# Native fp32 products in place of split ones in the fill of a cross-attention and FFN kernel

**Profiler page.** One profiled execution on the slowest core, in us unless ns is written; L12 is line 12 of the kernel. 1 busy time (PEld: TensorE's weight loads), 2 busy tenths in 40 slices (PEclk: granted clock), 3 DMA queues, 4 the chain that ended last, 5 costly groups with the idle time before them and its releaser, 6 DMA issues.

```text
span 261.3 us, 6284 instructions
## 1 busy us (share of the span) xinstructions
PE 237.5 (91%) x2388; PEld 221.3 (85%) x2388; DVE 190.8 (73%) x369; ACT 150.0 (57%) x294; POOL 133.6 (51%) x222
## 2 busy tenths in 40 slices
PE   6889799879777999999999999999799899999990
PEld 6789699878677999999999999899698799999980
DVE  5587779979956775779795979597869848653516
ACT  3664558448637656775767575656456455435430
POOL 6516596596793568356945395538435515020000
PEclk9999999999979999999999999999999999999998
DMA  6698328415412330233033312331100010010111
GB/s 194 193 333 227 92 68 240 108 38 143 109 37 72 92 104 23 76 90 98 27 107 97 92 35 64 94 80 54 42 3 4 2 43 0 3 41 0 44 40 40
DMA packets 22410, 21.24 MB, mean 81 GB/s; under 512 B 3046, under 2 KB 22118, under 8 KB 22374
## 3 DMA queue, kind: packets, MB, share of 16 engines
q1 hardware_dynamic: 22329, 20.82, 27.9%
q10 hardware_dynamic: 51, 0.01, 0.0%
HBM read 7.47 MB, written 2.10 MB: 37 GB/s over the span
## 4 chain that ended last, share of the span: by engine, by line
PE 69%; DVE 17%; DMA 3%; issue 3%; ACT 3%; SPq 3%; POOL 1%; POOLq 0%; DVEq 0%; ACTq 0%
PE p_y L941 18%; PE p_mm L830 5%; PE p_g L830 5%; PE p_g L831 5%; PE p_g L832 5%; PE p_mm L831 4%; PE p_mm L832 4%; PE p_s L873 4%; PE p_st L902 4%; DVE row_max L716 3%; DVE qk_rest L758 2%; PE p_t L839 2%; SPq L348 2%; PE p_o L1052 2%; DMA Q<-parts 2%
## 5 line engine op out<-in xcount | busy, mean ns | idle before, releaser
L941 PE MATMUL p_y<-w_proj_raw,h_act 128*128 128x256 f32 x240 | 58.8, 384 | 0.0
L423 POOL TENSOR_TENSOR prob<-prob 128x512 f16<-128x512 f32 x32 | 37.4, 1170 | 39.8 <-ACT prob L503 39.8
L716 DVE TENSOR_REDUCE row_max<-p_s 128x4 f32<-128x512 f32 x52 | 35.6, 684 | 30.2 <-PE p_s L873 28.0
L941 PEld LDWEIGHTS p_y<-w_proj_raw,h_act 128*128 128x128 f32 x240 | 43.2, 190 | 4.6
L503 ACT ACTIVATE prob<-p_st 128x512 f32<-128x512 f32 x64 | 38.1, 596 | 14.2 <-PE p_st L902 9.9
L830 PE MATMUL p_g<-x_hi,w_fc_hi 128*128 128x256 f32 x128 | 39.3, 307 | 0.0
L831 PE MATMUL p_g<-x_lo,w_fc_hi 128*128 128x256 f32 x128 | 36.1, 282 | 0.0
L832 PE MATMUL p_g<-x_hi,w_fc_lo 128*128 128x256 f32 x128 | 36.1, 282 | 0.0
L543 ACT ACTIVATE h_act<-p_g 128x512 f32<-128x512 f32 x32 | 19.1, 596 | 29.1 <-PE p_g L832 29.1
L787 DVE TENSOR_TENSOR prob<-prob 128x512 f16<-128x512 f32 x32 | 28.3, 883 | 0.0
L830 PEld LDWEIGHTS p_g<-x_hi,w_fc_hi 128*128 128x128 f32 x128 | 24.3, 190 | 0.3
(11 more groups left out here) (132 smaller groups left out, 624.2 us busy)
## 6 DMA issues: line engine op xcount, KB each, us to landing
K<-parts SPq DMA_DIRECT2D x42, 128.0 KB, 2.4
Q<-parts SPq DMA_DIRECT2D x42, 128.0 KB, 2.4
ctx_raw<-ctx_t SPq DMA_DIRECT2D x8, 256.0 KB, 2.7
out<-X SPq DMA_DIRECT2D x7, 256.0 KB, 2.2
X<-x SPq DMA_DIRECT2D x1, 1024.0 KB, 8.2
w_fc_raw<-wfc_t SPq DMA_DIRECT2D x1, 1024.0 KB, 11.3
w_proj_raw<-wproj_t SPq DMA_DIRECT2D x1, 1024.0 KB, 6.3
X<-x SPq DMA_DIRECT2D x2, 256.0 KB, 3.7
```

What stands on the lines that cost most here:

```text
L423: nc.gpsimd.tensor_tensor(prob_lo[:, i % PB, :], prob[:, i % PB, :], prob_hi[:, i % PB, :], ALU.subtract).then_inc(plo_pool_done, 1)
L716: nc.vector.tensor_reduce(row_max[:, n % 3, HQ * q:HQ * (q + 1)], scores(i), AX.X, ALU.max).then_inc(max_done, 1)
L941: return nc.tensor.matmul(y_bank(g, k), h_act[:, buf, j, S * k:S * (k + 1)], W_raw["proj"][:, 2 * i + j, :], start=2 * i + j == 0 and (k = ...
```

**Starting point.**

| what | us |
|---|---|
| profiled execution | 263.1 |
| its span | 261.3 |
| PE busy | 237.5 |
| DVE busy | 190.8 |
| ACT busy | 150.0 |
| POOL busy | 133.6 |
| VectorE, `lo` of W_fc, four slices, in 20 to 85 us | 3.3 (mean 818 ns) |
| VectorE, `lo` of Q's input, four, in 20 to 85 us | 2.7 (mean 681 ns) |
| SyncE, issue of one `Q<-parts` transfer in the chain | 0.56 to 0.62 |

**Task.**

```python
# x, ctx: (16, 128, 256); 16 heads of 16; FFN width 1024; all fp32
Q = layernorm(x) @ w_q.T + b_q;  K = ctx @ w_k.T + b_k;  V = ctx @ w_v.T + b_v
attn = softmax(Q K^T / 4) per head
x = x + (attn V) @ w_o.T + b_o
h = square(relu(layernorm(x) @ W_fc.T))            # FFN1
y = h @ W_proj.T                                   # FFN2
# 5 steps of a leaky integrate-and-fire count on y, hard threshold 1.0
x = x + spikes / 5
```

**Change tried.** Groups are counted from 0 in the code. Q of groups 1 to 3, K and V of groups 1 and 2, the output product of the first four images and FFN1 of group 0 become one native fp32 matmul per tile, 52 tiles of 128x256 in all; their `hi` copies go (or become the plain copy out of PSUM, into space of `y_in` and `spikes`), and their `lo` subtractions go. W_o and W_fc are split at u = 15 and 18 to 21 and no longer at u = -2 and 0 to 3. Q of group 1 moves one step earlier, Q and V of groups 2 and Q of group 3 two, and with them their transfers; the loads of ctx for groups 2 and 3 move four steps later. The raw weights get space of their own. 32 small matmuls are put ahead of the wait for the first row maxima.

```diff
-    WARM_UP, WARM = 56, 8
+    WARM_UP, WARM, WARM_ROWS = 56, 8, 32
...
-    LEAD_NORM, LEAD_XT, LEAD_V = [0, -5, -4], [0, -5, -4], [0, 2]
-    LEAD_QK, LEAD_V_C = [[0, 0], [0, 1]], [-2, 2]
+    LEAD_NORM, LEAD_XT, LEAD_V = [0, -5, -4], [0, -5, -3], [0, 2, 2]
+    LEAD_CTX, LEAD_XB = [0, -4, -4], [-3, -3] + [1] * (G - 2)
+    LEAD_QK, LEAD_V_C = [[0, 1, 2, 2], [0, 1]], [-2, 2, 2]
...
-    T_FC, T_PROJ = 0, 1
+    T_FC, T_PROJ, T_SPLIT_O = 18, 1, 15
...
+    NATIVE_OUT = 2 * GB
+
+    def native(kind, g):
+
+        return 1 <= g < (4, 3)[kind]
+
+    def splits(kind, g):
+
+        return sum(not native(kind, i) for i in range(g + 1))
...
-        q_space = Q[:, QKB - 1, :, :].rearrange("p h t -> p (h t)").bitcast(F32)
...
+        W_raw = {n: sb(f"w_{n}_raw", [P, c, w], F32)[:, :, :] for n, c, w in w_sizes}
+        xt_raw = x2_raw = y_in[:, :, :].rearrange("p k d -> p (k d)").rearrange("p (c t) -> p c t", c=C)
+        att_raw = spikes[:, 0, :].rearrange("p (c s) -> p c s", c=C)
...
-                    copy(xt_hi[:, :, :], p_t[:, :].rearrange("p (c t) -> p c t", c=C)).then_inc(xt_hi_done, 1)
+                    copy(xt_raw if native(0, g) else xt_hi[:, :, :], p_t[:, :].rearrange("p (c t) -> p c t", c=C)).then_inc(xt_hi_done, 1)
...
+                    if i == 0:
+                        warm(WARM_ROWS)
                     if q == 0:
                         pe.wait_ge(mrow_in, 16 * (n + 1))
...
                         for m in range(C):
                             cols = slice(P * m, P * (m + 1))
                             for c in range(C):
+                                if native(kind, g):
+                                    last = nc.tensor.matmul(p_qk(kind, g, m), W_raw[name][:, c, cols],
+                                                            (xt_raw, ctx_raw[:, :, :])[kind][:, c, :], start=c == 0, stop=c == C - 1)
+                                    continue
                                 last = product(p_qk(kind, g, m),
                                                (W_hi[name][:, c, cols], W_lo[name][:, c, cols]),
                                                (src[0][:, c, :], src[1][:, c, :]), c == 0, c == C - 1)
...
-                    t_reader = (xt_lo_done, g + 1)
+                    t_reader = (xt_hi_done, g + 1) if native(0, g) else (xt_lo_done, splits(0, g))
```

More of the change, by code:

```diff
@@ L186, in xattn_ffn_program @@
         w_sizes = [("k", C, D), ("q", C, D), ("v", C, D), ("o", C, D), ("fc", C, F), ("proj", FC, D)]
-        q_space = Q[:, QKB - 1, :, :].rearrange("p h t -> p (h t)").bitcast(F32)
-        W_raw = {n: q_space[:, C * D * i:C * D * (i + 1)].rearrange("p (c w) -> p c w", c=C)
-                 for i, (n, c, w) in enumerate(w_sizes[0:4])}
-        W_raw.update({n: sb(f"w_{n}_raw", [P, c, w], F32)[:, :, :] for n, c, w in w_sizes[4:]})
+        W_raw = {n: sb(f"w_{n}_raw", [P, c, w], F32)[:, :, :] for n, c, w in w_sizes}
+        xt_raw = x2_raw = y_in[:, :, :].rearrange("p k d -> p (k d)").rearrange("p (c t) -> p c t", c=C)
+        att_raw = spikes[:, 0, :].rearrange("p (c s) -> p c s", c=C)
         W_hi = {n: sb(f"w_{n}_hi", [P, c, w], F32R) for n, c, w in w_sizes[0:5]}
@@ L294, in load_ctx @@
             def load_ctx(g):
-                if g:
-                    sp.wait_ge(ctx_hi_done, g)
-                    sp.wait_ge(ctx_lo_done, g)
+                if g and native(1, g - 1):
+                    sp.wait_ge(qk_done[1], g)
+                    sp.wait_ge(v_done, g)
+                elif g:
+                    sp.wait_ge(ctx_hi_done, splits(1, g - 1))
+                    sp.wait_ge(ctx_lo_done, splits(1, g - 1))
                 sp.dma_start(ctx_raw[:, :, :], ctx_t[:, GT * g:GT * (g + 1)].rearrange("(c p) t -> p c t", p=P))\
@@ L331, in _ @@
                     if g:
[L332 to L337, removed]
                         if g >= QKB:
@@ L350, in _ @@
                                         .then_inc(stacked[kind], 16)
-                g = group_at(u, T_CTX + 2)
+                g = lead_at(u, T_CTX + 2, LEAD_CTX)
                 if g and g + 1 < G:
@@ L438, in _ @@
                 g = group_at(u, T_CTX + 1)
-                if g is not None and g != 1:
-                    pool.wait_ge(ctx_hi_done, g + 1)
+                if g is not None and not native(1, g):
+                    pool.wait_ge(ctx_hi_done, splits(1, g))
                     if g:
@@ L453, in _ @@
                                             V[:, g % VB, :, :, DH:2 * DH], ALU.subtract).then_inc(v_c, 1)
-                g = group_at(u, T_XB)
+                g = lead_at(u, T_XB, LEAD_XB)
                 if g is not None:
@@ L533, in _ @@
                         act.wait_ge(o_done, n)
-                    copy(att_hi[:, :, :], p_t[:, 0:D].rearrange("p (c s) -> p c s", c=C)).then_inc(ot_hi, 1)
+                    copy(att_raw if n < NATIVE_OUT else att_hi[:, :, :],
+                         p_t[:, 0:D].rearrange("p (c s) -> p c s", c=C)).then_inc(ot_hi, 1)
                 for j in range(FI):
@@ L544, in _ @@
                 g = group_at(u, T_CTX)
-                if g:
+                if g and not native(1, g):
                     act.wait_ge(ctx_in, 16 * (g + 1))
@@ L578, in _ @@
                         act.wait_ge(g_done, FI * g)
-                    copy(x2_hi[:, :, :], p_t[:, :].rearrange("p (c t) -> p c t", c=C)).then_inc(xt2_hi, 1)
+                    else:
+                        act.wait_ge(qk_done[0], FILL_GROUPS)
+                    copy(x2_hi[:, :, :] if g else x2_raw, p_t[:, :].rearrange("p (c t) -> p c t", c=C)).then_inc(xt2_hi, 1)
                 g = lead_at(u, T_XT, LEAD_XT)
@@ L610, in _ @@
                         normalise(xn2[:, k, :], 1, GB * g + k, xn2_done)
-                if u == T_WO:
+                if u == T_SPLIT_O:
                     split_hi("o", 0)
@@ L724, in _ @@
                 n = batch_at(u, T_OT + 1)
-                if n is not None:
+                if n is not None and n >= NATIVE_OUT:
                     dve.wait_ge(ot_hi, n + 1)
@@ L736, in _ @@
                                             V[:, g % VB, :, :, 0:DH], ALU.subtract).then_inc(v_r, 1)
[L737 to L742, removed]
                 if u == T_WO + 4:
@@ L773, in _ @@
                 g = lead_at(u, T_XT + 1, LEAD_XT)
-                if g is not None:
+                if g is not None and not native(0, g):
                     dve.wait_ge(xt_hi_done, g + 1)
@@ L778, in _ @@
                 g = group_at(u, T_XT2 + 1)
-                if g is not None:
+                if g:
                     dve.wait_ge(xt2_hi, g + 1)
@@ L813, in _ @@
                                           bias_v[:, :].unsqueeze(2).to_broadcast([P, C, P])).then_inc(bias_wide_done, 1)
-                if u == T_WO + 1:
+                if u == T_SPLIT_O + 1:
                     split_lo("o", 0)
@@ L913, in _ @@
                         if g == 0 and i == 0:
+                            pe.wait_ge(w_in["fc"], 16)
+                            pe.wait_ge(max_done, FILL)
+                        if g == 1 and i == 0:
                             pe.wait_ge(w_lo_done["fc"], W_SLICES)
-                            pe.wait_ge(max_done, FILL)
                         if i == 0:
-                            pe.wait_ge(xt2_lo, g + 1)
+                            pe.wait_ge(*((xt2_lo, g) if g else (xt2_hi, 1)))
                         if FI * g + i:
@@ L922, in _ @@
                             for c in range(C):
+                                if g == 0:
+                                    last = nc.tensor.matmul(p_g[:, j, :], W_raw["fc"][:, c, cols], x2_raw[:, c, :],
+                                                            start=c == 0, stop=c == C - 1)
+                                    continue
                                 last = product(p_g[:, j, :], (W_hi["fc"][:, c, cols], W_lo["fc"][:, c, cols]),
@@ L961, in _ @@
                             pe.wait_ge(w_lo_done[name], 1)
-                        pe.wait_ge((xt_lo_done, ctx_lo_done)[kind], g + 1)
+                        if native(kind, g):
+                            pe.wait_ge(w_in[name], 16)
+                            pe.wait_ge(*((xt_hi_done, g + 1), (ctx_in, 16 * (g + 1)))[kind])
+                        else:
+                            pe.wait_ge((xt_lo_done, ctx_lo_done)[kind], splits(kind, g))
                         src = ((xt_hi, xt_lo), (ctx_hi, ctx_lo))[kind]
@@ L986, in _ @@
                         for c in range(C):
+                            if native(1, g):
+                                last = nc.tensor.matmul(p_mm[:, D * k:D * (k + 1)], ctx_raw[:, c, toks], W_raw["v"][:, c, :],
+                                                        start=c == 0, stop=c == C - 1)
+                                continue
                             last = product(p_mm[:, D * k:D * (k + 1)], (ctx_hi[:, c, toks], ctx_lo[:, c, toks]),
@@ L997, in _ @@
                     last.then_inc(ot_done, 1)
-                    t_reader = (ot_lo, n + 1)
```

(11 more changed lines are left out.)

**After the run.** The kernel now needs 2.5% more time.

The changed kernel took 268.17 us (median of 11 runs, 266.12 to 269.82); the kernel before, run beside it, 262.89 us (10 runs, 259.55 to 265.89). The ratio is 1.0254, 95% interval 1.0201 to 1.0306: slower by 2.5%. Each ratio here compares only those runs that lie within 1.5% of the fastest of their kernel, so it is not the quotient of the two medians. The profiled execution after took 267.75 us, its span is 266.0 us (261.3 before).

What follows compares the result with a forecast made beforehand. TensorE's fixed order of products in the fill was taken to bound it, through matmuls and waits for late operands. About 8.5 to 9 us removed against 4 us added made 4.5 to 5 us less: 260.0 us, range 256.0 to 264.5.

Steps and rivals of the forecast that it cites:

- The sum: Over the whole kernel: waits and clock returned, about 8.5 to 9 us, against 4 us of longer products; 4.5 to 5 us less.
- The native products: On TensorE: 52 products at 0.07 to 0.08 us more each, about 4 us, most where TensorE has no slack.
- The 32 small matmuls: Ahead of the first row maxima: they fill a wait for a transfer and should cost nothing.
- The 3.5 us for Q's transfers: TensorE's longest waits, for transfers of Q's parts in groups 2 and 3: nearly all of 3.5 us comes back.
- The 1.4 us of the row-maximum transpose for the subtraction of Q's input: TensorE's wait for that subtraction in the fill: its 1.4 us go with the subtraction.
- The half clock behind the transfer's wait: Granted clock of 0.83 over 70 to 80 us, 1.7 us of full clock: most should return without the gap.
- The 1.3 us for the rest of Q or K: TensorE's wait in the fill: most of 1.3 us goes with VectorE's relief.
- The 0.6 us at the head: At the head: one subtraction on the chain goes, about 0.6 us.
- The way to the other side: W_fc's split, 3.3 us of VectorE, paid in full where FFN1 has begun; only half the waits return: about 268 us.

Runs made afterwards that it cites:

- GpSimd's work cut: Changed kernel with bias additions of groups 0 to 2 and the low part of group 3's context made for 16 columns only: 266.58 us, ratio to before 1.0176.

**Why the prediction was wrong.**

The forecast was 260.0 us, in a range of 256.0 to 264.5; measured were 268.17 us against 262.89 for the kernel before, 2.5% slower. (260.0 was 4.5 to 5 us off the 265.0 us of two runs; ten runs gave 262.89.) The main cause: the waits did not come back as time. The forecast had 6 to 7 us of waits and 1.7 us of clock returning to TensorE in the fill, against 4 us of longer products. These are TensorE's rows from 20 us to the exponential of quarter 25, of the 64 quarters of images counted from 0 (length, busy, matmuls, clock, DMA share, GB/s), first before and then after:

```profile
20.00:102.24 82.24, 72.94 (x836) 0.98 0.39 106
20.00:107.25 87.25, 77.88 (x817) 0.98 0.38 100
```

Idle time was 9.3 us before and 9.4 us after. Busy time grew by 4.9 us, with one stretch at half clock in either, and that is the loss of 5.0 us at quarter 25: the longer native products, about 3.4 us, and the 32 small matmuls, 1.7 us, account for it. (Counted from the first matmul on, work grew by 5.9 us and idle time fell from 11.4 to 10.6 us. That fall lies ahead of 20 us, where traces of kernels that are alike up to there differ by as much, 1.0 to 2.0 us; the 0.8 us of work beyond the 3.4 and 1.7 are not accounted for.) Idle time was 8.4 us with the native products alone in the old order, 10.7 with the new order alone, without native products, small matmuls and the transpose moved ahead of quarter 0, and 8.4 with native products and the new order but neither of these two edits at the head, each in one trace. So the native products gave 0.9 us of the 6 to 7 back, and the reordering, which was to bring the 3.5 us of the transfers, added nothing to it.

Point by point:

- **The sum.** Its terms, 3.5, 1.4, 1.3 and 0.6 us of waits and 1.7 us of clock, make 8.5 us at most, and not 8.5 to 9.

- **The native products, forecast as 4 us on TensorE.** Right in mechanism and nearly in size. Four products take 1.78 us in place of 1.49, and in a trace without a half-clock stretch the 52 products came to 3.4 us more than their split counterparts.

- **The 32 small matmuls, forecast to fill a wait and cost nothing.** Wrong. Without them the kernel took 265.43 us, ratio to before 1.0103 in place of 1.0254, and quarter 25 came 1.9 us earlier. The change also moves a transpose ahead of the first quarter; it holds TensorE until 30.70 us, past the transfer whose wait the small matmuls were to fill. With that transpose alone put back the kernel took 266.56 us, and quarter 25 came 2.1 us earlier; with both undone 264.98 us, and 2.4 us. So the two are mostly one loss, and I had read each edit by itself.

- **The 3.5 us for Q's transfers, forecast to come back.** The step that failed most. The wait did vanish, but others took its place. One is 1.9 us for the exponential of quarter 11. ScalarE's timeline after (start us, us, engine, line, what, in brackets the idle time before it):

```profile
60.77 0.60 ACT L510 ACTIVATE prob<-p_st 128x512 f32<-128x512 f32 x1
62.75 0.63 ACT L489 ACTIVATE parts<-qk_rest 128x512 bf16<-128x512 f32 x1 [1.39 <-DVE qk_rest L762]
63.29 0.82 ACT L573 ACTIVATE parts<-p_mm,bias_qk 128x256 bf16<-128x256 f32 x2
64.00 1.08 ACT L497 ACTIVATE xn<-X,shift,rstd 128x256 f32<-128x256 f32 x2
64.98 0.59 ACT L510 ACTIVATE prob<-p_st 128x512 f32<-128x512 f32 x1
```

and that of the kernel before:

```profile
57.28 0.60 ACT L503 ACTIVATE prob<-p_st 128x512 f32<-128x512 f32 x1
58.98 0.84 ACT L565 ACTIVATE parts<-p_mm,bias_qk 128x256 bf16<-128x256 f32 x2 [1.10 <-PE p_mm L832]
59.71 1.09 ACT L490 ACTIVATE xn<-X,shift,rstd 128x256 f32<-128x256 f32 x2
60.70 0.59 ACT L503 ACTIVATE prob<-p_st 128x512 f32<-128x512 f32 x1
```

  With Q two steps earlier, the copy of its second part, which has to wait for VectorE, stands in ScalarE's queue ahead of the exponential: 4.2 us from one exponential to the next, 3.4 before. This wait appears with the new order also where all products stay split (2.0 us) and not where the native products run in the old order; there 2.4 us of the transfer's wait remain instead. Moving Q thus exchanged one wait for another.

- **The 1.4 us of the row-maximum transpose for the subtraction of Q's input, forecast to go.** 0.4 us is left of it, but the same transposes now wait 1.6 us for GpSimd's split of the row maxima, and 0.5 us for nothing that the profile shows. GpSimd's timeline after:

```profile
71.27 0.22 POOL L401 TENSOR_SCALAR var_eps<-mean_var 128x2 f32<-128x2 f32 x1 [1.97 <-DVE mean_var L798]
...
77.50 1.04 POOL L430 TENSOR_TENSOR prob<-prob 128x512 f16<-128x512 f32 x1
78.51 0.73 POOL L439 TENSOR_SCALAR m_rest<-row_max 128x16 f32<-128x16 f32 x1
...
80.31 0.22 POOL L443 TENSOR_TENSOR m_parts<-m_rest,m_parts 128x16 bf16<-128x16 f32 x1
```

  From 71.27 to 80.53 us GpSimd works through this line without a wait: two normalisations, two subtractions on exponentials, the moved bias addition (1.27 us) and the split. Before, the same line without the addition ended at 75.11 us, and TensorE, which had waited for a transfer until 73.51 us, came to it only at 78.24. So this wait stood hidden behind the transfer's. The addition is not its main part: with 1.0 us taken out of it, its other columns left out, and also with the additions at their old steps, the line took 8.6 us in place of 9.3, but TensorE came to its end 0.4 us sooner, counted from the line's start, and the wait was still 1.4 us.

- **The half clock behind the transfer's wait, forecast to go.** Wrong: the granted clock is 0.83 over 10 us before and after. After, it follows the 1.6 us for the split row maxima and lies on FFN1, of which four products then took 2.72 us. I had put the fall of the clock down to one wait. The changed kernel has three waits of 1.6 to 1.9 us in the fill, and its clock fell behind the last of them alone. Without the small matmuls the same three waits stand there and it fell at 65.2 us, behind the wait for the exponential; with GpSimd's work cut it fell behind none. What decides between them is not shown.

- **The 1.3 us for the rest of Q or K, forecast mostly to go with VectorE's relief.** Unchanged, 1.3 us in every trace: at that step VectorE's result hangs on TensorE's own product just ahead of it. In the kernel before, that product ends at 81.96 us, a row maximum (0.66 us) and the rest itself (0.89 us) follow on VectorE, and TensorE goes on at 83.70.

- **The 0.6 us at the head, forecast to go.** Nothing of it arrived. The subtraction went, and Q of group 1 started at 19.06 us in place of 20.97, but the transfer of the first row maxima, which set the start of quarter 0 before, was issued at 26.69 us in place of 26.38.

- **The way to the other side.** Its time, 268 us, was met, but by luck, as its mechanism was not: the late split of W_fc cost next to nothing. From quarter 19 to 25, where it falls, the kernel needed 19.0 us in place of 18.8.

Taken apart, and brought to one half-clock stretch each (1.7 us a stretch, half of 3.4 us; an estimate from one trace per kernel), quarter 25 comes 1.5 us later with the native products alone, 1.2 us with the new order alone without the two edits at the head, 2.7 us with both, and 5.0 us with the head edits as well. The medians bear the signs out, with 1.4%, 2.3%, 1.1% and 2.5%, but not these sizes, as the number of half-clock stretches differs from kernel to kernel. That the head edits cost about half of the loss is shown by taking them out; how the rest divides between the native products and the new order is an estimate. Why the new order with split products drew more half-clock stretches stays open.

**What to carry to other kernels.**

A wait seen at the engine that sets the time is worth no more than its distance to the next one: before booking it as a gain, look at what each engine's queue would be doing at the new time, one operation at a time. An operation that is moved earlier in a program is also moved ahead of something in every in-order queue that serves it; a copy that must wait, put ahead of an exponential, takes the exponential with it. Fillers for a wait are to be read together with whatever else is moved to the same place.

**What was not expected of the hardware.**

GpSimd and VectorE lengthened one another. In the changed kernel a subtraction of VectorE ran beside GpSimd's addition (start us, us, what):

```profile
74.12 1.27 POOL L468 TENSOR_TENSOR X<-X,bias_o 128x512 f32<-128x512 f32 x1
74.18 1.82 DVE L791 TENSOR_TENSOR prob<-prob 128x512 f16<-128x512 f32 x1
```

With the addition cut to 16 columns, 0.25 us long, the same subtraction took 0.81 us:

```profile
74.62 0.25 POOL L470 TENSOR_TENSOR X<-X,bias_o 128x32 f32<-128x32 f32 x1
74.68 0.81 DVE L793 TENSOR_TENSOR prob<-prob 128x512 f16<-128x512 f32 x1
74.95 0.58 POOL L401 TENSOR_SCALAR var_eps<-mean_var 128x2 f32<-128x2 f32 x1
```

and GpSimd's next small operation took 0.58 us beside it, where the same one at 71.27 us, beside no such subtraction, took 0.22 in the changed kernel. The Trainium skill, "SBUF — State Buffer", section "SBUF: two separate sides", says that a VectorE operation with two SBUF inputs and a GpSimd operation that reads SBUF exclude each other for a whole instruction; the trace agrees with it: in both cases the subtraction ended 0.6 us after GpSimd's addition (76.00 against 75.39 us, 75.49 against 74.87), as if it had been held up to the addition's end.

Ahead of quarter 25 the half clock came in stretches of one length, 3.4 us at 1.2 GHz, and once as two of them without a pause, on whatever work was then under way: on transposes and small matmuls before, on FFN1 after, on the output product in other runs.
